# Mixture-of-experts stage of a fused block: tail results of two units sent together, routing and batch border moved

## The chip, the cores and the metric

The kernel runs on one core of one Trainium2 chip. The metric is device time in microseconds (us), from the first to the last instruction and what lies around them; the time of the kernel before is the median of three runs.

## The reference

The function is a block of six layers over two sequences (batches) of 1024 tokens of width 128: a small feed-forward layer, attention, the same feed-forward layer again, a mixture of experts (MoE), a two-way state-space layer (Mamba), and the same MoE again. The change lies in the two MoE passes and in the end of the second feed-forward layer, which runs beside the first of them.

```
router_logits = x @ gate_w.T
expert_weights = softmax(router_logits)            # 8 experts
selected = top_k(expert_weights, 2)
capacity = int(s * 2 / 8 * 1.25)                   # s = 1024 tokens of a batch: 320 slots
count = cumsum(one_hot(selected))                  # place of each token in its expert's slots
dispatch = einsum('bsm,bsec->ebcm', x, dispatch_mask)   # the tokens in their slots
h1 = einsum('ebcm,emh->ebch', dispatch, w1);  h3 = the same with w3       # hidden width 448
expert_out = einsum('ebch,ehm->ebcm', silu(h1) * h3, w2)
final = einsum('ebcm,bsec->bsm', expert_out, combine_mask)
...
x = x + 0.5*ffn(norm(x)); x = x + attn(norm(x)); x = x + 0.5*ffn(norm(x))
x = x + 0.5*moe(norm(x)); x = x + mamba(norm(x)); x = x + 0.5*moe(norm(x))
```

So each batch has 8 experts with 320 slots each.

## The kernel before

**Units and chunks.** A unit is one expert on the 320 slots of one batch. There are 32: units 0 to 7 are batch 0 and 8 to 15 batch 1 of the first MoE (`HALF` = 16, `E_` = 8), 16 to 31 the second MoE. The hidden width of 448 is cut into four chunks (`FCH` = 4), three of 128 and one of 64. Below, (u, c) is chunk c of unit u. For each chunk TensorE (PE) makes h1 and h3 (`hidden`, L1467; L1463 for the chunk of 64), ScalarE (ACT) takes the silu (L1477), VectorE (DVE) multiplies (`gating`, L1492). A chunk's matmuls wait until the gating of the chunk two before it is done; each gating counts one on the semaphore `gated`.

**Way in and way out.** The router's places send every token's row by indirect DMA into slots in HBM (`scatter`, GpSimd (POOL), L1394). The sync engine (SP) loads the slots of a unit into one of three buffers (`load`, L1411 and L1413), PE transposes them into one PSUM bank (`turn`, L1428), and DVE copies them out (`take`, L1438). After the hidden chunks, PE multiplies with w2 (`results_even`, `results_odd`, L1497), ACT keeps the result (`keep`, L1530), PE turns it back through the same bank as `turn` (`turn_back`, L1538), ACT weighs it with the token's probability (`weigh`, L1558), and POOL sends it by indirect DMA to the tokens' rows in HBM (`send`, L1565): per unit three transfers of 128, 128 and 64 rows. `address` on DVE (L1448 to L1451) works out the targets of a unit; it waits until the sends of the unit that had the buffer before (four units earlier) have landed (`y_out`). `fetch` (SP, L1579) reads a batch's rows back once all its sends have landed, and `combine` (DVE, L1586 and L1588) adds them to x.

**Order.** Each engine has its own program, written out by hand with the places of all side work; every engine runs its program in order, and semaphores tie them. Two units share the chunk of 64 (`PAIRED`: u // 2 in the table), and then unit u - 3 is turned back at (u, 0) and unit u - 2 at (u, 2), for odd u; an unpaired unit u is turned back at (u + 2, 0). In the table of before the pair 6, 7 is not in `PAIRED`.

**What surrounds the change.** In units 0 to 5 the second feed-forward layer is finished for the last 512 tokens of batch 1: `ffn.take`, 16 hidden units (`UNITS_AT`: a relu on ACT, L1151, and an addition on DVE, L1173), `ffn.output` on PE (L1184), `ffn.finish` and the norm's statistics on DVE (L1192, L1038, L1041), `invert`, `normalise` (L1081), the norm's turn on PE (L1089) and its copy on ACT (L1096). Then comes the routing of those tokens: `logits` (PE, L1305), `shift` (DVE), `exp` (ACT, with a table load on either side), `pick` (DVE), `counts` (PE, L1315), `put` (DVE, L1383), and eight scatters. Units 8 to 15 need all of batch 1 scattered. At the border (u == 8) PE first ends unit 7 and turns back unit 6, and only then turns unit 8 (`if u == E_`). At (10, 1) and (10, 2) DVE combines batch 0.

## Time and profile before

| | us |
|---|---|
| median of 3 runs (857.21 to 862.16) | 859.68 |
| profiled execution | 861.79 |
| its span, first to last instruction | 860.0 |
| TensorE busy | 733.1 (85%) |
| VectorE / ScalarE / GpSimd busy | 511.5 / 553.5 / 321.7 |
| mean granted TensorE clock | 0.949 of full |

The busy shares are means over stages that differ. The first MoE runs from 331 to 485 us of the span, Mamba to about 709, the second MoE from there to the end. PE is the engine that is busiest in both MoE passes, so a stretch is read there by its length against that of two undisturbed units, and by what PE waits for in it.

### The profile page before, as it was taken

The numbers are of one execution on the slowest core, as the hardware profiler recorded it, in microseconds if no ns is written. First come the engines' busy times: TensorE is split into PE (matmuls) and PEld (weight loads), VectorE is DVE, ScalarE is ACT, GpSimd is POOL, SyncE is SP. The second block draws the span as 40 slices with busy tenths as digits, with TensorE's granted clock in tenths as the row PEclk, the third lists the DMA queues.
The fourth block names the chain that finished last, engine by engine and source line by source line (L and its number), as shares of the span: only waits on it lengthen the run. The fifth ranks groups of instructions, "written<-read, shape, count | busy, mean of one in ns | idle before, by whom it ended". The sixth has DMA issues, their size and how long they took to land.

```text
span 860.0 us, 13671 instructions
## 1 busy us (share of the span) xinstructions
PE 733.1 (85%) x4312; PEld 395.3 (46%) x4312; DVE 511.5 (59%) x1506; ACT 553.5 (64%) x957; POOL 321.7 (37%) x346
## 2 busy tenths in 40 slices
PE   2499999989999987988989798897997958999980
PEld 1332222212133223554555466685776745666650
DVE  7777443205855736752667389797797957533341
ACT  4357997889998973643367775976868623444440
POOL 5070003301000432437123556564674560564343
PEclk9899999999999997998999898998999988899996
DMA  4046924522592211112210010000000010221313
GB/s 129 1 154 186 186 79 87 196 82 69 184 268 68 79 36 31 44 39 64 75 28 22 28 47 2 1 2 1 1 2 1 18 53 18 62 64 52 86 43 94
DMA packets 63372, 57.55 MB, mean 67 GB/s; under 512 B 8260, under 2 KB 51385, under 8 KB 63040
## 3 DMA queue, kind: packets, MB, share of 16 engines
q1 hardware_dynamic: 57888, 47.84, 20.0%
q0 software_dynamic: 5120, 8.68, 3.1%
q8 instruction: 38, 0.62, 0.3%
q14 instruction: 38, 0.31, 0.1%
q10 hardware_dynamic: 288, 0.10, 0.1%
HBM read 28.64 MB, written 29.05 MB: 67 GB/s over the span
## 4 chain that ended last, share of the span: by engine, by line
PE 28%; DVE 11%; issue 7%; POOL 6%; ACT 5%; DMA 2%; POOLq 0%; SPq 0%; DVEq 0%; ACTq 0%
PE ps_main L1467 11%; PE ps_main L1497 7%; PE ps_side L1785 2%; DVE mb_act L1821 2%; POOL moe_slots L1394 2%; PE ps_main L1428 1%; PE ps_main L1463 1%; POOL mb_z L1997 1%; DVE moe_hid L1492 1%; PE ps_main L1853 1%; POOL mb_y_in L1995 1%; PE ps_main L1538 1%; DVE mb_y_in L1985 1%; DMA moe_back<-moe_rows 1%; ACT mb_cut L1841 1%
## 5 line engine op out<-in xcount | busy, mean ns | idle before, releaser
L647 ACT ACTIVATE attn_p<-attn_ps 128x1024 f32<-128x1024 f32 x256 | 241.2, 1047 | 33.7 <-PE attn_ps L662 26.0
L662 PE MATMUL attn_ps<-attn_p,attn_v 128*32 128x512 f32 x1024 | 137.4, 608 | 5.7 <-issue 5.5
L1467 PE MATMUL ps_main<-moe_xsT,moe_w 128*128 128x320 f32 x384 | 130.9, 469 | 11.2 <-DVE moe_hid L1492 6.1
L1477 ACT ACTIVATE moe_act_h<-ps_main 128x320 f32<-128x320 f32 (+1 forms) x128 | 55.1, 433 | 103.8 <-PE ps_main L1467 77.0
L1492 DVE TENSOR_TENSOR moe_hid<-moe_act_h,ps_main 128x320 f32<-128x320 f32 (+1 forms) x128 | 61.9, 485 | 93.8 <-ACT moe_act_h L1477 55.8
L1394 POOL DMA_INDIRECT moe_slots<-rows,moe_scatter_at x64 | 63.9, 998 | 101.6 <-issue 30.2
L640 PE MATMUL attn_ps<-attn_q_rows,attn_k_rows 64*128 64x512 bf16 x448 | 84.0, 387 | 10.9 <-ACT attn_p L647 8.1
L1467 PEld LDWEIGHTS ps_main<-moe_xsT,moe_w 128*128 128x128 f32 x384 | 70.2, 199 | 45.1 <-issue 25.0
L640 PEld LDWEIGHTS attn_ps<-attn_q_rows,attn_k_rows 64*128 64x128 bf16 x448 | 20.4, 93 | 132.8 <-ACT attn_p L647 117.0
L1497 PE MATMUL ps_main<-moe_hid,moe_w 128*128 128x320 f32 (+1 forms) x256 | 74.2, 460 | 3.2 <-DVE moe_hid L1492 3.2
L1565 POOL DMA_INDIRECT moe_rows<-moe_y,moe_dest x48 | 46.1, 961 | 69.6 <-ACT moe_y L1558 47.7
L1821 DVE SCALAR_TENSOR_TENSOR mb_act<-mb_padded,mb_taps,mb_act 128x1024 f32<-128x1024 f32 x48 | 67.8, 1423 | 2.4 <-ACT mb_act L1812 1.8
L1497 PEld LDWEIGHTS ps_main<-moe_hid,moe_w 128*128 128x128 f32 (+1 forms) x256 | 41.7, 193 | 31.9 <-issue 13.3
L1129 POOL TENSOR_TENSOR x_sb<-x_sb,bout_half 128x1024 f32<-128x1024 f32 (+1 forms) x5 | 9.8, 1951 | 107.1 <-issue 63.9
L407 POOL TENSOR_SCALAR attn_parts<-attn_q 128x512 bf16<-128x512 f32 x4 | 2.5, 617 | 119.4 <-DVE attn_q L383 119.4
L1841 ACT ACTIVATE mb_cut<-mb_strict,mb_a 128x128 f32<-128x128 f32 x128 | 40.5, 392 | 2.0 <-DVE mb_a L1773 2.0
L1853 PE MATMUL ps_main<-mb_incl,mb_cut 128*128 128x128 f32 x256 | 38.5, 298 | 3.7 <-ACT mb_e_seg L1877 2.1
L662 PEld LDWEIGHTS attn_ps<-attn_p,attn_v 128*32 128x32 f32 x1024 | 20.7, 108 | 44.2 <-issue 36.5
L1173 DVE SCALAR_TENSOR_TENSOR attn_work<-attn_work,w_sb 128x512 f32<-128x512 f32 (+1 forms) x59 | 39.4, 683 | 1.7 <-ACT attn_work L1151 0.2
L1853 PEld LDWEIGHTS ps_main<-mb_incl,mb_cut 128*128 128x128 f32 x256 | 34.5, 208 | 7.4 <-issue 5.4
L1995 POOL TENSOR_TENSOR mb_y_in<-mb_y_in,mb_y_old 128x256 f32<-128x256 f32 x21 | 24.1, 1146 | 34.5 <-DVE mb_y_in L1985 34.4
L679 DVE COPY attn_mixed<-attn_ps 128x512 f32<-128x512 f32 x16 | 11.0, 689 | 43.0 <-PE attn_ps L662 43.0
(238 smaller groups left out, 1357.9 us busy)
## 6 DMA issues: line engine op xcount, KB each, us to landing
moe_slots<-zeros SPq DMA_DIRECT2D x4, 1380.0 KB, 13.4
attn_q_rows<-attn_q_parts SPq DMA_DIRECT2D x36, 128.0 KB
attn_k_rows<-attn_k_parts SPq DMA_DIRECT2D x36, 128.0 KB
moe_w<-in_w SPq DMA_DIRECT2D x3, 1536.0 KB, 11.6
moe_rows<-zeros SPq DMA_DIRECT2D x4, 1024.0 KB, 15.2
moe_back<-moe_rows SPq DMA_DIRECT2D x16, 256.0 KB, 3.5
attn_q_parts<-attn_parts SPq DMA_DIRECT2D x4, 768.0 KB, 3.8
attn_k_parts<-attn_parts SPq DMA_DIRECT2D x4, 768.0 KB, 5.3
```

Source lines behind the costliest of these rows:

```text
L640: ins = self.core.nc.tensor.matmul(into, self.k_rows[rows, ring, pair, keys], self.q_rows[rows, ring, pair, queries], start=True, stop=True)
L647: self.core.nc.scalar.activation(self.p[:, w % self.PB, :, :].rearrange("p a n -> p (a n)"), self.ps_s[:, w % self.SB, :, :].rearrange("p ...
L662: ins = self.core.nc.tensor.matmul(self.ps_av[32 * i:32 * i + 32, :], self.v[:, b * TPB + kt, HGROUPS * i + m, :], self.p[:, w % self.PB, ...
L1394: nc.gpsimd.indirect_dma_start(self.slots[r], bass.IndirectOffsetOnAxis(self.scatter_at[:, b, k, j:j + 1], 0), self.row_of[:, b * TPB + j, ...
L1467: self.core.nc.tensor.matmul(ps[:, w % 2, 0:CAP], wt[:, e, c * P:(c + 1) * P], self.xsT[:, u % 2, :], start=True, stop=True).then_inc(self ...
L1477: self.core.nc.scalar.activation(self.act_h[into, w % 2, :], self.ps_h1[rows, w % 2, 0:CAP], ACT.Silu).then_inc(self.silu_done, 1)
L1492: self.core.nc.vector.tensor_tensor(self.hid[rows, u % 2, c, :], self.act_h[rows, w % 2, :], bank[rows, w % 2, 0:CAP], ALU.mult)\
L1497: return self.core.nc.tensor.matmul(self.y_bank(u)[:, 0:CAP], self.w2[rows, u % E_, c, :], self.hid[rows, u % 2, c, :], start=start, stop= ...
L1565: self.core.nc.gpsimd.indirect_dma_start(self.rows[u // E_], bass.IndirectOffsetOnAxis(self.dest[0:n, u % self.OUT, s:s + 1], 0), self.y[u ...
L1821: ins = self.core.nc.vector.scalar_tensor_tensor(out, src, tap, out, ALU.mult, ALU.add)
L1841: self.core.nc.scalar.activation(self.cut[:, g % 2, hh, :], self.strict[:, di, :], ACT.Copy, scale=self.a[:, n, di * NH + hh:di * NH + hh ...
L1853: ins = nc.tensor.matmul(self.ps_seg[:, hh * P:(hh + 1) * P], self.cut[:, g % 2, hh, :], self.incl[:, di, :], start=True, stop=True)
```

## The change

- **One transfer for the tails.** An odd unit puts its last 64 rows on partitions 64 to 127, in the buffer of the even unit before it (`slot_rows`, `buffer_of`). An even unit now sends two transfers of 128 rows, an odd unit its own two and then one of 128 rows with the tails of both. `address` writes the targets in two instructions in place of one; `sends_of` counts 48 for even buffers and 32 for odd ones.
- **`address` later.** The targets of unit u - 1 are worked out after the gating of (u, 0), no longer at the end of unit u - 1.
- **Feed-forward and routing earlier in the programs.** `UNITS_AT` ends at (2, 0) in place of (2, 2); `ffn.output` stands at (2, 1) in place of (2, 3); the norm's turn at (3, 1) in place of (3, 3); the logits at (3, 2) in place of (4, 0); the counts at (4, 1) in place of (4, 3).
- **Scatter spaced.** The pairs of scatters wait for gated 19, 21, 23 and 25, no longer 20, 21, 22 and 23, and the send of unit 4 waits for gated 31.
- **The border like any other.** The pair 6, 7 is in `PAIRED`, the block `if u == E_` is gone, and unit 8 is turned at (7, 1).

```diff
-    PAIRED = (0, 1, 2, 4, 5, 6, 8, 9, 10, 11, 12, 13, 14)
+    PAIRED = (0, 1, 2, 3, 4, 5, 6, 8, 9, 10, 11, 12, 13, 14)
...
+    def slot_rows(self, u, s):
+        low = self.REST * (u % 2) if s == self.FULL else 0
+        return slice(low, low + self.CHUNKS[s][1])
+
+    def buffer_of(self, u, s):
+        return (u - u % 2 if s == self.FULL else u) % self.OUT
+
+    def sends_of(self, buffer):
+        return 16 * (self.FULL + 1 - buffer % 2)
...
-            dve.wait_ge(self.y_out[at], 48 * (u // self.OUT))
+            dve.wait_ge(self.y_out[at], self.sends_of(at) * (u // self.OUT))
...
-        nc.vector.tensor_tensor(self.dest[:, at, :], self.second[:, at, :], row[:, :, self.TOKEN], ALU.add).then_inc(self.sent, 1)
+        rows, last = self.slot_rows(u, self.FULL), self.FULL
+        nc.vector.tensor_tensor(self.dest[:, at, 0:last], self.second[:, at, 0:last], row[:, 0:last, self.TOKEN], ALU.add)
+        nc.vector.tensor_tensor(self.dest[rows, self.buffer_of(u, last), last:last + 1], self.second[rows, at, last:last + 1], row[rows, last, self.TOKEN:self.TOKEN + 1],
+                                ALU.add).then_inc(self.sent, 1)
...
-        for s, (c0, n) in enumerate(self.CHUNKS):
-            self.core.nc.gpsimd.indirect_dma_start(self.rows[u // E_], bass.IndirectOffsetOnAxis(self.dest[0:n, u % self.OUT, s:s + 1], 0),
-                                                   self.y[u % self.OUT][0:n, s, :], None, bounds_check=TOPK * T - 1, oob_is_err=False)\
-                .then_inc(self.y_out[u % self.OUT], 16)
+        for s in range(self.FULL + u % 2):
+            at = self.buffer_of(u, s)
+            self.core.nc.gpsimd.indirect_dma_start(self.rows[u // E_], bass.IndirectOffsetOnAxis(self.dest[:, at, s:s + 1], 0),
+                                                   self.y[at][:, s, :], None, bounds_check=TOPK * T - 1, oob_is_err=False)\
+                .then_inc(self.y_out[at], 16)
...
-        UNITS_AT = {(1, 0): (0, 1), (1, 1): (2, 3), (1, 2): (4, 5), (1, 3): (6, 7), (2, 0): (8, 9), (2, 1): (10, 11, 12), (2, 2): (13, 14, 15)}
+        UNITS_AT = {(1, 0): (0, 1, 2), (1, 1): (3, 4, 5, 6), (1, 2): (7, 8, 9), (1, 3): (10, 11, 12), (2, 0): (13, 14, 15)}
...
-                    if u == E_:
-                        moe.results_odd(pe, u - 1, FCH * u)
-                        moe.turn_back(pe, u - 2)
-                        moe.turn(pe, u)
...
-                            if u + 1 < HALF and u + 1 != E_:
+                            if u + 1 < HALF:
                                 moe.turn(pe, u + 1)
...
-                        if u == 4 and c == 3:
+                        if u == 4 and c == 1:
                             moe.counts(pe, 2)
...
                     if u == 2:
                         for n in range(0, TOPK * GROUP, 2):
-                            pool.wait_ge(moe.gated, FCH * 5 + n // 2)
+                            pool.wait_ge(moe.gated, FCH * 4 + 3 + n)
                             moe.scatter(pool, 2, n, n + 2)
+                    if u == 4:
+                        pool.wait_ge(moe.gated, FCH * 7 + 3)
                     moe.send(pool, u)
...
+                        if c == 0 and u:
+                            moe.address(dve, u - 1)
...
-                    moe.address(dve, u)
```

Three places in PE's program show the moves. The names are out<-in and the sizes rows x columns; `moe_w` stands for w1 and w3 (128x320, L1467, now L1484) and for w2 (L1497, now L1514).

The first place is PE in units 3 to 4, around the logits and the counts. Before:

```order
L1305 MATMUL ps_side<-moe_gate,norm_xT 128x8 x4
L1467 MATMUL ps_main<-moe_xsT,moe_w 128x320 x2
L1428 MATMUL ps_main<-ident,moe_xs 128x128 x2
L1428 MATMUL ps_main<-ident,moe_xs 128x64
L1467 MATMUL ps_main<-moe_xsT,moe_w 128x320 x2
L1497 MATMUL ps_main<-moe_hid,moe_w 128x320 x5
L1463 MATMUL ps_main<-moe_xsT,moe_w_rest 128x320
L1315 MATMUL ps_side<-moe_picked,moe_tri 128x32 x5
L1315 MATMUL ps_side<-moe_picked,moe_tri 128x24
L1315 MATMUL ps_side<-moe_picked,moe_tri 128x16
L1315 MATMUL ps_side<-moe_picked,moe_tri 128x8
```

Now:

```order
L1318 MATMUL ps_side<-moe_gate,norm_xT 128x8 x4
L1480 MATMUL ps_main<-moe_xsT,moe_w_rest 128x320
L1484 MATMUL ps_main<-moe_xsT,moe_w 128x320 x4
L1442 MATMUL ps_main<-ident,moe_xs 128x128 x2
L1442 MATMUL ps_main<-ident,moe_xs 128x64
L1328 MATMUL ps_side<-moe_picked,moe_tri 128x32 x5
L1328 MATMUL ps_side<-moe_picked,moe_tri 128x24
L1328 MATMUL ps_side<-moe_picked,moe_tri 128x16
L1328 MATMUL ps_side<-moe_picked,moe_tri 128x8
L1484 MATMUL ps_main<-moe_xsT,moe_w 128x320 x2
L1514 MATMUL ps_main<-moe_hid,moe_w 128x320 x5
L1480 MATMUL ps_main<-moe_xsT,moe_w_rest 128x320
```

The counts stood behind (4, 2), the results of unit 3 (x5) and (4, 3); they now stand ahead of all three.

The second place is PE from (7, 1) to (8, 0), the border. Before:

```order
L1467 MATMUL ps_main<-moe_xsT,moe_w 128x320 x2
L1497 MATMUL ps_main<-moe_hid,moe_w 128x320 x4
L1467 MATMUL ps_main<-moe_xsT,moe_w 128x320 x2
L1538 MATMUL ps_main<-ident,mb_mt 128x128 x2
L1538 MATMUL ps_main<-ident,mb_mt 64x128
L1463 MATMUL ps_main<-moe_xsT,moe_w_rest 128x320
L1497 MATMUL ps_main<-moe_hid,moe_w 128x320 x4
L1538 MATMUL ps_main<-ident,mb_e_seg 128x128 x2
L1538 MATMUL ps_main<-ident,mb_e_seg 64x128
L1428 MATMUL ps_main<-ident,moe_xs 128x128 x2
L1428 MATMUL ps_main<-ident,moe_xs 128x64
L1467 MATMUL ps_main<-moe_xsT,moe_w 128x320 x4
```

Now:

```order
L1484 MATMUL ps_main<-moe_xsT,moe_w 128x320 x2
L1514 MATMUL ps_main<-moe_hid,moe_w 128x320 x3
L1442 MATMUL ps_main<-ident,moe_xs 128x128 x2
L1442 MATMUL ps_main<-ident,moe_xs 128x64
L1484 MATMUL ps_main<-moe_xsT,moe_w 128x320 x2
L1556 MATMUL ps_main<-ident,mb_mt 128x128 x3
L1480 MATMUL ps_main<-moe_xsT,moe_w_rest 128x320
L1484 MATMUL ps_main<-moe_xsT,moe_w 128x320 x4
```

The results of unit 7 (the second x4) and the turn back of unit 6 (from `mb_e_seg`) have left the border, and the turn of unit 8 (`moe_xs`) has moved up to (7, 1).

The third place is PE in unit 9. `mb_e_seg` holds the results of an even unit, `mb_mt` those of an odd one. Before:

```order
L1467 MATMUL ps_main<-moe_xsT,moe_w 128x320 x2
L1538 MATMUL ps_main<-ident,mb_mt 128x128 x2
L1538 MATMUL ps_main<-ident,mb_mt 64x128
L1467 MATMUL ps_main<-moe_xsT,moe_w 128x320 x2
L1497 MATMUL ps_main<-moe_hid,moe_w 128x320 x3
L1428 MATMUL ps_main<-ident,moe_xs 128x128 x2
L1428 MATMUL ps_main<-ident,moe_xs 128x64
L1467 MATMUL ps_main<-moe_xsT,moe_w 128x320 x2
```

Now:

```order
L1484 MATMUL ps_main<-moe_xsT,moe_w 128x320 x2
L1556 MATMUL ps_main<-ident,mb_e_seg 128x128 x2
L1556 MATMUL ps_main<-ident,mb_e_seg 64x128
L1484 MATMUL ps_main<-moe_xsT,moe_w 128x320 x2
L1514 MATMUL ps_main<-moe_hid,moe_w 128x320 x3
L1442 MATMUL ps_main<-ident,moe_xs 128x128 x2
L1442 MATMUL ps_main<-ident,moe_xs 128x64
L1484 MATMUL ps_main<-moe_xsT,moe_w 128x320 x2
L1556 MATMUL ps_main<-ident,mb_mt 128x128 x3
L1480 MATMUL ps_main<-moe_xsT,moe_w_rest 128x320
```

Unit 7 (`mb_mt`) was turned back behind (9, 0); it now follows (9, 2), and unit 6 takes its place.

## Rows read from the trace of the kernel before

**Rows 1.** The page: its first line.
```profile
span 860.0 us, 13671 instructions
```

**Rows 2.** Stretches: start:end length, busy us (instructions) by engine, PEclk, DMA share, GB/s.
```profile
341.90:358.10 16.20, 14.72 (x60) 9.24 (x59) 13.58 (x37) 11.95 (x26) 7.35 (x12) 1.00 0.14 40
...
358.10:376.30 18.20, 15.58 (x78) 10.45 (x77) 12.01 (x60) 8.64 (x20) 5.74 (x6) 1.00 0.13 35
...
376.30:390.60 14.30, 14.04 (x57) 9.01 (x58) 6.51 (x23) 5.73 (x16) 8.05 (x9) 1.00 0.16 47
...
390.60:413.00 22.40, 18.64 (x60) 10.93 (x59) 5.51 (x16) 7.30 (x21) 14.02 (x15) 0.85 0.21 58
...
399.70:411.00 11.30, 9.67 (x26) 5.53 (x26) 1.71 (x6) 2.17 (x6) 7.04 (x8) 0.70 0.17 49
...
520.00:526.00 6.00, 3.70 (x25) 3.34 (x25) 5.79 (x15) 2.09 (x7) 3.88 (x4) 0.80 0.00 0
...
805.10:819.30 14.20, 13.95 (x57) 8.90 (x56) 5.45 (x16) 5.86 (x18) 5.71 (x7) 1.00 0.16 43
```

**Rows 3.** Groups by line, VectorE, 342 to 358: busy us, mean ns, idle before.
```profile
L1173 DVE SCALAR_TENSOR_TENSOR mb_act<-mb_act,w_sb 128x256 f32<-128x256 f32 x15 | 7.2, 481 | 0.9
...
L1492 DVE TENSOR_TENSOR moe_hid<-moe_act_h,ps_main 128x320 f32<-128x320 f32 (+1 forms) x9 | 4.3, 483 | 1.2 <-ACT moe_act_h L1477 0.9 <-PE ps_main L1467 0.2
```

**Rows 4.** TensorE in time order, units 2 to 5: start, us, work, idle before.
```profile
351.81 1.32 PE L1467 MATMUL ps_main<-moe_xsT,moe_w 128*128 128x320 f32 x4 [0.30 <-DVE moe_hid L1492]
...
357.14 1.13 PE L1184 MATMUL ps_side<-wout_sb,mb_act 128*128 128x128 f32 x8 [0.88 <-DVE mb_act L1173]
...
367.22 0.66 PE L1089 MATMUL ps_side<-ident,rows 128*128 128x128 f32 x4 [2.28 <-DVE rows L1081]
...
371.27 1.34 PE L1467 MATMUL ps_main<-moe_xsT,moe_w 128*128 128x320 f32 x4
...
375.88 0.35 PE L1315 MATMUL ps_side<-moe_picked,moe_tri 128*128 128x32 bf16 x8
...
376.31 1.31 PE L1467 MATMUL ps_main<-moe_xsT,moe_w 128*128 128x320 f32 x4
```

**Rows 5.** TensorE in time order, at the batch border.
```profile
399.69 4.03 PE L1497 MATMUL ps_main<-moe_hid,moe_w 64*128 64x320 f32 x8 [1.39 <-DVE moe_hid L1492]
...
406.56 3.69 PE L1467 MATMUL ps_main<-moe_xsT,moe_w 128*128 128x320 f32 x8 [0.58 <-DVE moe_xsT L1438]
```

**Rows 6.** GpSimd, then VectorE, in time order, ahead of the border.
```profile
389.05 0.97 POOL L1394 DMA_INDIRECT moe_slots<-rows,moe_scatter_at  x1 [0.30 <-issue]
...
395.01 0.17 DVE L1448 TENSOR_SCALAR moe_second<-moe_first_slots 128x3 f32<-128x3 f32 x1 [3.27 <-DMA moe_rows<-mb_y,moe_dest]
```

**Rows 7.** From the turn back of unit 7 to unit 11, four engines.
```profile
414.16 0.49 PE L1538 MATMUL ps_main<-ident,mb_mt 128*128 128x128 f32 x3
...
418.88 0.91 POOL L1565 DMA_INDIRECT moe_rows<-mb_y_old,moe_dest  x1 [0.30 <-issue]
...
420.98 2.01 SPq L1579 DMA_DIRECT2D moe_back<-moe_rows  x4
...
424.43 0.69 DVE L1586 TENSOR_TENSOR x_sb<-x_sb,moe_back 128x512 f32<-128x512 f32 x1 [1.26 <-DMA moe_back<-moe_rows]
...
427.69 1.31 PE L1467 MATMUL ps_main<-moe_xsT,moe_w 128*128 128x320 f32 x4 [0.73 <-DVE moe_hid L1492]
```

**Rows 8.** TensorE in time order, units 28 and 29, an undisturbed pair.
```profile
805.14 1.31 PE L1467 MATMUL ps_main<-moe_xsT,moe_w 128*128 128x320 f32 x4
...
812.64 1.24 PE L1467 MATMUL ps_main<-moe_xsT,moe_w 128*128 128x320 f32 x4
...
818.43 0.49 PE L1538 MATMUL ps_main<-ident,mb_mt 128*128 128x128 f32 x3
```

**Rows 9.** GpSimd in time order, the last sends of the kernel.
```profile
843.44 0.91 POOL L1565 DMA_INDIRECT moe_rows<-mb_y,moe_dest  x1 [0.30 <-issue]
...
847.21 0.91 POOL L1565 DMA_INDIRECT moe_rows<-mb_y_old,moe_dest  x1 [0.30 <-issue]
```

59 lines of the change are left out of this document (30 added, 29 removed).

## Prediction

> **What bounds the kernel now.** I read first the stretches of the first MoE pass, then TensorE in time order there, and for each wait the engine that it names. A pair of undisturbed units takes 14.20 us: (28, 0) starts at 805.14, (29, 0) at 812.64, so an even unit has 7.50 and an odd one 6.70, with 13.95 us busy [rows 2, 8]. Units 5 and 6 also take about that, 14.3 [rows 2]. Three stretches are longer. Units 1 and 2 take 16.2, and VectorE is busy for 13.58 of them; units 3 and 4 take 18.2 [rows 2]. There PE waits for the feed-forward chain: 0.88 for the last addition ahead of `ffn.output` and 2.28 for the normalised rows ahead of the norm's turn [rows 4]. The third is the border: from 390.60 to 413.00, units 7 and 8 take 22.4, some 8.2 more than a pair [rows 2]. Part of that is waits (1.39 ahead of unit 7's results [rows 5]), part is clock: from 399.7 to 411.0 the granted clock is 0.70 [rows 2], and eight matmul records take 4.03 us [rows 5]. A mean of 0.70 between full speed and half is 60% of 11.3 us at half, two slow periods of 3.4, each of which loses 1.7.
>
> So the border is worth up to 8 us. Two things decide how much of it stays: what moving the feed-forward and routing chain forward costs, and when batch 0's results come back, since VectorE at (10, 1) already waits 1.26 for them [rows 7].
>
> **The change, part by part.** Times are those of the profiled execution (861.79, its span 860.0 [rows 1]); the median of the runs is 859.68, 2.1 lower, and I add the sum to the median. A measurement of this kernel can tell about 0.5%, 4.3 us, from no change.
>
> *Term A, units 1 to 4: +4.7, and +1.7 for clock.* No instruction of the feed-forward and routing chain goes away; the programs only meet it sooner. How much sooner can it run? The last addition ends when VectorE gets there. VectorE has 15 additions of 0.48 between 342 and 358 with 0.9 idle ahead of them [rows 3], so it is the bound already. In the new order three instructions no longer stand ahead of the last addition (the gatings of (2, 1) and (2, 2) and a copy); at about 0.48 each [rows 3] that is some 1.5 us, and `ffn.output` runs at 355.6 in place of 357.14. But PE meets it ahead of (2, 2), the results of unit 1 and (2, 3), which in the trace took from 351.81 until the wait ended at 357.14 less 0.88, 4.45 us [rows 4]. So PE waits for VectorE there, about 2.5 us. From the output to the norm's turn passed 10.1 us (357.14 to 367.22 [rows 4]). That chain now has two more things in it: the address of unit 2 ahead of `normalise`, and ahead of `invert` a gating (2, 3) that waits for PE's results; I take 11.3, so the turn is at 366.9. From the turn to the counts passed 8.7 (to 375.88 [rows 4]); I take 9.1, as the gating of (3, 3) stands behind ScalarE's two table loads. The counts then run at 376.0, no sooner than before. What stood ahead of them now stands behind: (4, 2), the results of unit 3 and (4, 3), 4.6 us from 371.27 to 375.88 [rows 4]. So (5, 0), at 376.31 before [rows 4], starts at 381.0: +4.7. Were the two links no longer than before, the counts would run at 374.4, and the term would be +3.1. PE waits for about 2.5 us in each of two places. The trace has such waits: from 520 to 526 PE is busy for 3.70 of 6 us, and the mean clock is 0.80 [rows 2]. I count one slow period, 1.7; none and two are the bounds.
>
> *Term B, (5, 0) to (8, 0): -8.4.* Before: 376.31 to 406.56, 30.25 us [rows 4, 5]. Without the border it is a pair and an odd unit, 14.20 + 6.70 = 20.9 [rows 8]. Two waits can be in it. The slots of unit 8: the last two scatters wait for the gating of (6, 0), then take two pitches of 0.97 + 0.30 [rows 6], a landing like a send's (418.88 to 420.98, 2.1) and a read (at most 420.98 to 424.43, 3.45) [rows 7], together 8.1 us. PE reaches the turn of unit 8 about 9.6 us after that gating (the rest of unit 6 and some 4 us of unit 7). So the turn doesn't wait, with 1.5 to spare. The second is the address of unit 6, which waits for the sends ahead of it: before, VectorE stood still for 3.27 [rows 6]. Now the even buffer also needs the tail that goes with unit 3, and the sends of units 2 and 3, five pitches, stand behind the last scatter on GpSimd: I get some 4 us. Behind it on VectorE wait the gating of (7, 1) and the copy of unit 8, for which PE's turn back of unit 5 waits; PE has the even results, the turn and (7, 2) meanwhile, and I leave 0.9 of it. 21.8 in place of 30.25 is -8.4; the bounds are -9.3 (no wait) and -5.4 (the slots late by 3). The send of unit 4 now waits for gated 31 in (7, 2); behind it on GpSimd stand the sends of 4 and 5, five pitches, which land by about 9 us later, and the address of unit 8, which needs them, stands in (9, 0), as late as that or later: nothing.
>
> On splitting, the Trainium skill, Perfetto Trace Analysis, section DMA Optimizations, has two rules that pull apart: batch small transfers, and split transfers so that some may start sooner. The trace bears on the second: the wait of 3.27 is for a whole unit's sends, and by that rule joining tails makes it longer, by which the sum would have the 0.9 above; by the first alone it would have none.
>
> *Term C, (8, 0) to (11, 0): +5.7.* With the pair 6, 7 in `PAIRED`, unit 7 is turned back behind (9, 2), no longer behind (9, 0). In rows 8 that place is 13.3 us after the even unit's start (805.14 to 818.43). From there the chain is fixed: before, turn back at 414.16, last send at 418.88, fetch at 420.98, combine at 424.43, (11, 0) at 427.69, together 13.5 [rows 7]. So (11, 0) comes 26.8 after (8, 0), and before it was 21.1 (406.56 to 427.69 [rows 5, 7]). VectorE, which reaches the combine at about 18, waits 5 us in place of 1.26. PE waits behind it, as gating (10, 2) is queued there. Whatever PE gains ahead of (8, 0), it hands over 5.7 of it here; the bounds are 5 and 6.
>
> *The tails: -1.2.* 96 sends become 80. GpSimd's time for 64 rows (0.91) is near that for 128 (0.97) [rows 6, 9], so each one that goes frees a pitch; but between the ends GpSimd is busy for 5.71 of 14.2 us of a pair [rows 2], so that hides it. At the end nothing does: the last four sends go out in a row from 843.44 to 847.21 [rows 9]; the first of them, unit 30's 64 rows, goes away, and unit 31's three follow that much sooner: -1.2, between -1.3 and 0 (if a landing with twice the rows is slower by as much).
>
> *At nothing:* one more instruction of VectorE in each `address`, hidden as VectorE is busy for 5.45 of 14.2 us in a pair [rows 2] (uncovered in units 1 to 4, at most 0.5); turns back with 128 columns in place of 64 for the odd tails, where three turns take 0.49 [rows 8], so at most 0.08 more for each of 16 units, 1.3 in all on PE, hidden where it waits; the memset of 128 partitions; SP's loads, which wait for `address` and so start a chunk later, take at most 3.45 [rows 7] and are turned most of a unit later.
>
> Sum: 4.7 + 1.7 - 8.4 + 5.7 - 1.2 = +2.5, so 859.7 + 2.5 = 862.2.
>
> **Rivals.**
> *The chain keeps ahead (faster).* If additions and routing run ahead of PE as far as their places moved, the 2.28 of rows 4 goes and nothing takes its place: A is -2.3, no slow period, and -2.3 - 8.4 + 5.7 - 1.2 = -6.2, 853.5. For it: PE waited 2.28 there. Against: VectorE's 13.58 of 16.2 us [rows 2] and a chain with no link removed.
> *The clock (slower).* PE's new waits, two in units 1 to 4 and 5 us ahead of (11, 0), are each followed by half speed, as at the border before [rows 2, 5]; two more periods at 1.7 each make +5.9, 865.6. It decides from the second slow period on. Against: behind (11, 0) PE waits for VectorE anyway. By the Trainium skill, TensorE: Matmul & The Clock Gate, section on the HAM clock gate, the slow clock is the default and activity releases it; the trace agrees with the direction (0.70 behind the border's waits).
> *The slots come late (slower).* If the spaced scatters or their landing take 4.5 us longer than I count, the turn of unit 8 waits 3 us: +5.5, 865.2. Against: the 1.5 us to spare.
>
> **How the numbers follow.** The forecast has 0.53, the chain ahead 0.11, the clock 0.26, the late slots 0.10. The likeliest one's own range is 859 to 864. The range from 857 to 867 leaves out the fast case and little above. Faster by over 0.5% (under 855.4): 0.11, the fast case. Slower (over 864.0): the two slow cases, 0.36. Within: 0.53.
>
> **What would show it.** Right: a wait of 2 us or more ahead of `ffn.output` at (2, 1); the counts at about 376 and (5, 0) at 380 to 383; no wait ahead of the turn of unit 8, with (8, 0) at 402 to 405; VectorE waiting some 5 us for the fetch at (10, 1), and (11, 0) at 429 to 432; 1.2 us less between unit 31's results and the last fetch. Wrong: (5, 0) at 377 or earlier refutes A; a combine without a long wait refutes C; a clock under 1.00 in several stretches between 345 and 385 speaks for the clock.

## The result, and the profile after

The changed kernel is slower: median 871.17 us of ten runs (866.91 to 873.58) against 861.16 of before (855.07 to 862.57); ratio 1.0132, 95% interval 1.0106 to 1.0158. The forecast was 862.2, with 857 to 867 as its range. The profiled execution took 871.1 with a span of 869.3, which is 9.3 more than before [rows 1].

The page's first line, then five stretches of the changed kernel (start:end, length, busy us and instructions of PE, PEld, DVE, ACT, POOL, the granted clock, DMA share, GB/s), as in [rows 2]:

```profile
span 869.3 us, 13671 instructions
```

```profile
358.20:377.40 19.20, 15.41 (x67) 9.95 (x66) 11.02 (x59) 9.41 (x21) 4.93 (x5) 0.96 0.08 23
...
396.60:418.80 22.20, 20.75 (x86) 13.44 (x85) 9.19 (x31) 9.15 (x26) 10.08 (x11) 1.00 0.21 60
...
430.00:440.00 10.00, 7.96 (x21) 5.03 (x22) 8.63 (x38) 3.38 (x8) 1.57 (x2) 0.66 0.07 18
...
717.10:747.10 30.00, 26.49 (x100) 18.88 (x101) 19.25 (x99) 11.12 (x18) 1.97 (x2) 0.73 0.11 25
...
815.90:830.20 14.30, 13.91 (x57) 8.86 (x57) 5.77 (x18) 5.93 (x17) 4.25 (x5) 1.00 0.14 36
```

A granted clock of 1.00 is 2.4 GHz; half clock, 1.2 GHz, is the slow clock of what follows. The border's clock is 1.00 now (0.85 before), but there is a stretch at 0.66 behind the combine that before did not have, and the start of the second MoE is at 0.73, where before had 0.80:

```profile
709.60:739.60 30.00, 26.52 (x108) 18.07 (x109) 21.73 (x118) 11.95 (x20) 3.90 (x4) 0.80 0.10 26
```

TensorE of the changed kernel in time order (start, us, work, idle before it and what ended it):

```profile
355.82 1.74 PE L1184 MATMUL ps_side<-wout_sb,mb_act 128*128 128x128 f32 x8 [2.60 <-DVE mb_act L1173]
...
375.06 1.31 PE L1484 MATMUL ps_main<-moe_xsT,moe_w 128*128 128x320 f32 x4 [2.54 <-issue]
...
377.40 0.36 PE L1328 MATMUL ps_side<-moe_picked,moe_tri 128*128 128x32 bf16 x8 [0.60 <-DVE moe_picked L1372]
...
382.29 1.24 PE L1484 MATMUL ps_main<-moe_xsT,moe_w 128*128 128x320 f32 x4
...
404.44 1.24 PE L1484 MATMUL ps_main<-moe_xsT,moe_w 128*128 128x320 f32 x4
...
417.91 0.49 PE L1556 MATMUL ps_main<-ident,mb_mt 128*128 128x128 f32 x3
...
432.02 2.47 PE L1484 MATMUL ps_main<-moe_xsT,moe_w 128*128 128x320 f32 x4 [5.40 <-DVE moe_hid L1509]
...
453.16 2.62 PE L1514 MATMUL ps_main<-moe_hid,moe_w 64*128 64x320 f32 x10 [1.20 <-DVE moe_hid L1509]
...
817.58 1.31 PE L1484 MATMUL ps_main<-moe_xsT,moe_w 128*128 128x320 f32 x4 [0.39 <-issue]
```

The rows are, in this order: the output at (2, 1), (4, 1), the counts, (5, 0), (8, 0), the turn back of unit 7, (11, 0), the results of unit 11 at (12, 2), and chunk 1 of an even unit of the second MoE. Then, on VectorE, GpSimd and SyncE, the `address` of unit 6 [rows 6] and the chain from unit 7 on, as in [rows 7]:

```profile
402.14 0.17 DVE L1462 TENSOR_SCALAR moe_second<-moe_first_slots 128x3 f32<-128x3 f32 x1 [3.57 <-DMA moe_rows<-mb_y,moe_dest]
...
422.77 0.97 POOL L1585 DMA_INDIRECT moe_rows<-mb_y,moe_dest  x1 [0.30 <-issue]
...
425.06 2.01 SPq L1599 DMA_DIRECT2D moe_back<-moe_rows  x4
...
428.77 0.69 DVE L1606 TENSOR_TENSOR x_sb<-x_sb,moe_back 128x512 f32<-128x512 f32 x1 [5.94 <-DMA moe_back<-moe_rows]
```

Both traces start the stretch alike (unit 1's first chunk at 341.89 and 341.82). Set side by side by the same PE instructions:

| stretch | forecast | by the two traces | lag behind before at its end |
|---|---|---|---|
| A, to (5, 0) | +6.4 | +6.0 | +6.0 |
| B, to (8, 0) | -8.4 | -8.1 | -2.1 |
| C, to (11, 0) | +5.7 | +6.5 | +4.3 |
| (11, 0) to (12, 0) | 0 | +1.5 | +5.8 |
| (12, 0) to (15, 0) | 0 | +1.3 | +7.1 |
| to the second MoE's first turn | 0 | +0.5 | +7.5 |
| from there to (18, 3) | 0 | +2.7 | +10.2 |
| to unit 31's turn back | 0 | +0.7 | +10.8 |
| to the end | -1.2 | -1.5 | +9.3 |

In this execution the three large terms hold within 0.8. What the forecast lacked is in the five rows that it had at zero: 1.46, 1.26, 0.45, 2.66 and 0.66, 6.5 together.

### The profile page after: what moved, and what is told of

It is laid out like the page before. It is cut to its first block, busy times and chain, and to the rows that moved or that the text cites. A ratio compares the mean times of both kernels' runs of the same rounds, so it can differ in the third digit from the quotient of the medians.

```text
span 869.3 us, 13671 instructions
## 1 busy us (share of the span) xinstructions
PE 737.6 (85%) x4312; PEld 399.6 (46%) x4312; DVE 515.2 (59%) x1538; ACT 555.8 (64%) x957; POOL 309.3 (36%) x330
## 4 chain that ended last, share of the span: by engine, by line
PE 32%; DVE 10%; issue 6%; ACT 6%; POOL 5%; DMA 2%; SPq 0%; POOLq 0%; DVEq 0%; ACTq 0%
PE ps_main L1484 12%; PE ps_main L1514 7%; PE ps_side L1805 3%; DVE mb_act L1841 2%; PE ps_main L1480 1%; PE ps_main L1442 1%; POOL moe_slots L1407 1%; PE ps_main L1873 1%; POOL mb_z L2017 1%; PE ps_main L1556 1%; POOL mb_y_in L2015 1%; DVE moe_hid L1509 1%; DMA moe_back<-moe_rows 1%; POOL mb_h_dec L1959 1%; DVE mb_y_in L2005 1%
## 5 line engine op out<-in xcount | busy, mean ns | idle before, releaser
L647 ACT ACTIVATE attn_p<-attn_ps 128x1024 f32<-128x1024 f32 x256 | 241.2, 1047 | 33.7 <-PE attn_ps L662 26.0
L1484 PE MATMUL ps_main<-moe_xsT,moe_w 128*128 128x320 f32 x384 | 134.6, 478 | 18.6 <-DVE moe_hid L1509 11.3
L1484 PEld LDWEIGHTS ps_main<-moe_xsT,moe_w 128*128 128x128 f32 x384 | 72.3, 205 | 53.9 <-issue 34.8
L1514 PE MATMUL ps_main<-moe_hid,moe_w 128*128 128x320 f32 (+1 forms) x256 | 72.3, 454 | 2.8 <-DVE moe_hid L1509 2.8
L1585 POOL DMA_INDIRECT moe_rows<-moe_y,moe_dest x40 | 39.7, 992 | 85.7 <-ACT moe_y L1577 61.2
L1514 PEld LDWEIGHTS ps_main<-moe_hid,moe_w 128*128 128x128 f32 (+1 forms) x256 | 41.1, 191 | 31.3 <-issue 13.7
L1585 POOL DMA_INDIRECT moe_rows<-mb_y,moe_dest x24 | 23.8, 991 | 38.5 <-ACT mb_y L1577 24.9
```

The lines of the kernel that those rows point to most:

```text
L647: self.core.nc.scalar.activation(self.p[:, w % self.PB, :, :].rearrange("p a n -> p (a n)"), self.ps_s[:, w % self.SB, :, :].rearrange("p ...
L1484: self.core.nc.tensor.matmul(ps[:, w % 2, 0:CAP], wt[:, e, c * P:(c + 1) * P], self.xsT[:, u % 2, :], start=True, stop=True).then_inc(self ...
L1514: return self.core.nc.tensor.matmul(self.y_bank(u)[:, 0:CAP], self.w2[rows, u % E_, c, :], self.hid[rows, u % 2, c, :], start=start, stop= ...
L1585: self.core.nc.gpsimd.indirect_dma_start(self.rows[u // E_], bass.IndirectOffsetOnAxis(self.dest[:, at, s:s + 1], 0), self.y[at][:, s, :], ...
```

## The experiments

Theory after the comparison: PE meets a chain that is no shorter (A), the border's gain is handed over at the combine (C), and behind these come small delays and slow clock that the sum had at nothing. Rivals: the tails, or the moved `address`, made A's and C's terms; or the slow clock has nothing to do with the change. Ratios are to the kernel before on the same chip, with 95% intervals; the last two columns come from one profiled execution each.

| kernel | ratio | first turn of the second MoE to (18, 3), us | clock in the 30 us from that turn |
|---|---|---|---|
| before / changed / changed again | 1 / 1.0132 / 1.0122 | 30.96 / 33.62 / 33.66 | 0.80 / 0.73 / 0.73 |
| tails alone | 1.0133 (1.0092 to 1.0174) | 29.49 | 0.85 |
| border alone | 1.0006 (0.998 to 1.0033) | 29.76 | 0.84 |
| chain alone | 1.0086 (1.006 to 1.0112) | 29.61 | 0.85 |
| address alone | 1.0003 (0.9971 to 1.0035) | 33.14 | 0.73 |
| changed, three sends | 1.0029 (0.9999 to 1.0058) | 29.57 | 0.85 |
| changed, tails exchanged | 1.0058 (1.0031 to 1.0085) | 30.28 | 0.83 |
| changed, old chain | 1.0056 (1.0033 to 1.0079) | 30.04 | 0.89 |
| changed, 6 and 7 turned back two chunks sooner | 1.0094 (1.0064 to 1.0125) | 29.68 | 0.85 |
| changed, 6 and 7 not paired | 1.0049 (1.0019 to 1.0078) | 32.99 | 0.73 |
| before, border, 6 and 7 not paired | 0.9955 and 0.994 | 30.81 and 29.44 | 0.80 and 0.86 |
| the same with exchanged tails and moved address | 0.9979 (0.9953 to 1.0006) | 30.26 | 0.84 |
| changed, transposes in the waits | 1.0131 (1.0087 to 1.0175) | 29.82 | 0.84 |
| changed, matmuls in the waits | 1.0075 (1.0049 to 1.0101) | 27.41 | 1.00 |
| before, border, 6 and 7 not paired, transposes | 0.9976 (0.9949 to 1.0004) | 28.50 | 0.93 |
| before, border, 6 and 7 not paired, matmuls | 0.9902 (0.9879 to 0.9926) | 29.02 | 0.89 |

### Each part alone

**Tails alone.** The kernel before with `slot_rows`, `buffer_of`, `sends_of` and what calls them, all places as before.

> The kernel before with the joined tails alone: the border, the order of the feed-forward and routing chain and the place of address are those of before. Theory (the copy of an odd unit's 64 rows, which now stands on partitions 64 to 127, ends 0.14 later, and the next chunk of PE waits for it): the gap ahead of chunk 1 of the even units is 0.39 in place of 0.25, so a pair takes 14.34, +0.14 for each of some 14 pairs, +2.0; the joined last transfers give back 1.2 to 1.5; together about +0.6 against the kernel before (ratio 1.000 to 1.002). Rival (the 0.14 comes from the moved address, as its four instructions now stand between two gatings): pairs of 14.20, gaps of 0.25, and the 1.2 to 1.5 stand alone, ratio 0.998 to 0.999.

Measured 1.0133 (872.18): neither. VectorE's wait in the `address` of unit 6, and PE behind it:

```profile
399.58 0.17 DVE L1462 TENSOR_SCALAR moe_second<-moe_first_slots 128x3 f32<-128x3 f32 x1 [5.95 <-DMA moe_rows<-mb_y,moe_dest]
```

```profile
400.74 2.17 PE L1484 MATMUL ps_main<-moe_xsT,moe_w 128*128 128x320 f32 x4 [3.27 <-DVE moe_hid L1509]
```

The wait was 3.27 [rows 6] and PE's 0.54. The even buffer is free only when unit 3's sends, too, have landed, and in the old order that stands ahead of unit 7's gatings. PE's 2.7 more and the half clock behind it (the four records take 2.17, no longer 1.31) make 4.0 from (5, 0) to unit 7's last chunk; the gaps of 0.39 are there too. Another 5.9 come from unit 8's last chunk to (13, 0): at the combine the fetch takes 4.95 to land in place of 3.45, and half clock follows there and in unit 12; why the fetch is slower stays open. And 3.2 come already in units 1 to 4, where PE runs at half clock behind the wait ahead of the norm's turn (2.36; in before the same wait, 2.28, has full clock behind it). So this trace doesn't show that all of the loss comes from the tails. By the Trainium skill, Perfetto Trace Analysis, section DMA Optimizations, splitting transfers may let some start sooner. This run goes the same way: an even unit's tail now leaves only with the odd unit's, and VectorE's wait for the buffer is 2.7 longer.

**Border alone.** The pair 6, 7 in `PAIRED`, the block `if u == E_` gone:

```diff
-                    if u == E_:
-                        moe.results_odd(pe, u - 1, FCH * u)
...
-                            if u + 1 < HALF and u + 1 != E_:
+                            if u + 1 < HALF:
```

> The kernel before with the batch border as any other alone: unit 7 paired and turned back behind (9, 2); tails, chain and address as before. Theory (the border's gain is real and handed over at the combine): (8, 0) comes 6 to 8 sooner, VectorE waits some 5 for the fetch at (10, 1), and a slow period of 1.4 to 1.7 follows it, so units 5 to 12 together gain between 0 and 2: ratio 0.997 to 1.001. Rival (the wait at the combine is there only because units 1 to 4 were longer): 6 to 8 sooner at (8, 0) and at (11, 0) too, ratio 0.990 to 0.993.

Measured 1.0006, as the theory has it: unit 8's last chunk is 7.0 sooner, unit 11's only 0.95. Where it goes, on VectorE and on PE:

```profile
422.07 0.69 DVE L1586 TENSOR_TENSOR x_sb<-x_sb,moe_back 128x512 f32<-128x512 f32 x1 [5.84 <-DMA moe_back<-moe_rows]
```

```profile
425.32 2.47 PE L1467 MATMUL ps_main<-moe_xsT,moe_w 128*128 128x320 f32 x4 [5.30 <-DVE moe_hid L1492]
```

The combine's wait of 1.26 [rows 7] is 5.84, with nothing else changed, and the chunk behind it runs at half clock (2.47 in place of 1.31).

**Chain alone.** `UNITS_AT` and the places of output, turn, logits, counts and `put` as changed, with the scatters' waits.

> The kernel before with the feed-forward and routing chain at its new places alone (and the scatters' waits that go with them); border, tails and address as before. Theory (PE meets a chain that is no shorter): (5, 0) starts 5 to 6 later than in before, with one wait of 2 to 3 ahead of the output at (2, 1) and one of about as much in unit 4; at the border up to 3 come back, as the scatters are done sooner relative to PE; ratio 1.003 to 1.007. Rival (the moved address and the longer address in units 1 to 4 made most of the 6): (5, 0) only 2 to 3 later, ratio 0.999 to 1.002.

Measured 1.0086, above the theory's interval. (5, 0) stands at 386.65, and this execution's unit 1 at 2.05 later than before: 8.3 net, 6.3 of them already at (2, 3), ahead of which the output now stands, the rest mostly clock (the results of unit 3 take 3.78 in place of 2.62). The waits are where the forecast put them, 2.36 ahead of the output and 2.40 ahead of (4, 1). The rival falls: no tail and no `address` is moved here.

**Address alone.**

```diff
                         moe.gating(dve, u, [c])
+                        if c == 0 and u:
+                            moe.address(dve, u - 1)
...
-                    moe.address(dve, u)
...
```

The second MoE has the same edit.

> The kernel before with address alone moved from the end of a unit to behind the first gating of the next. Theory (in units 12 and 14 VectorE has the step sizes and convolutions of the next stage too, and address now stands ahead of the gating that unit 11's and unit 13's results wait for): the waits of PE at (12, 2) and (14, 2) grow by some 0.6 each, +1.3 by (15, 0); the pairs of the second MoE stay at 14.20 with gaps of 0.25; units 1 to 4 within 0.5; ratio 1.000 to 1.003. Rival (the moved address is the whole difference between the sum of the parts and the changed kernel, in the pairs as well): gaps of 0.39, pairs of 14.34, ratio 1.003 to 1.006.

Measured 1.0003; pairs stay at 14.20 with gaps of 0.25. The two places of the theory, PE ahead of the results of units 11 and 13:

```profile
446.04 4.93 PE L1497 MATMUL ps_main<-moe_hid,moe_w 64*128 64x320 f32 x10 [0.90 <-DVE moe_hid L1492]
...
468.71 2.62 PE L1497 MATMUL ps_main<-moe_hid,moe_w 64*128 64x320 f32 x10 [0.57 <-DVE moe_hid L1492]
```

Before has 0.55 and 0.24 there, so 0.35 and 0.33 more; the changed kernel, whose `address` has four instructions, has 1.20 and 0.86, 1.3 more in all. So about half of that is due to the place. The joined tails make the other half: the changed kernel with three sends again, below, has 0.90 and 0.57 there too.

### Parts taken out of the change

**Three sends again.** The changed kernel without the tails' edits.

> The changed kernel with three sends for each unit, as before; chain, border, address and scatters as changed. Theory (joined tails cost much only with the old border, where the address of unit 6 stands ahead of everything; without it PE has other work): pairs of 14.20 in place of 14.34 (about -0.9 over the second MoE and -0.5 in the first), the end 1.2 to 1.5 later, (8, 0) within 1 of the changed kernel; 0 to 1 less than the changed kernel, ratio 1.009 to 1.013. Rival (the joined tails are most of the loss, as in the kernel with these alone, 1.0133): 5 or more less than the changed kernel, ratio 1.001 to 1.006.

Measured 1.0029: some 8 less than the changed kernel, the rival's number. Its trace does not show where 8 would come from. The wait in the `address` of unit 6 falls from 3.57 to 1.00, and PE's at the turn back of unit 5, 0.95, is all that it can give; the pairs are 14.20 again, units 12 to 15 take 0.6 less, the end 1.4 more, and the start of the second MoE takes 29.57 in place of 33.62. The profiled execution (870.49, near the highest of ten, 861.81 to 870.79) is only 3.9 shorter than the changed kernel's from unit 1 on. So the gain that the trace shows is no more than the clock at a place that the edit doesn't touch, and what makes the rest of the 8 is open.

**Tails exchanged.**

```diff
-        low = self.REST * (u % 2) if s == self.FULL else 0
+        low = self.REST * (1 - u % 2) if s == self.FULL else 0
...
```

The memset that clears unused rows moves with it.

> The changed kernel with the places of the tails exchanged: the even unit's 64 rows on partitions 64 to 127, the odd unit's on 0 to 63. Theory (the copy on partitions 64 to 127 ends 0.14 later; in an odd unit that delays the 64-row silu that chunk 1 of the next even unit waits for, in an even unit ScalarE has room behind it): the gap ahead of chunk 1 of the even units is 0.25 again and a pair takes 14.20; 1 to 2 less than the changed kernel, ratio 1.010 to 1.013. Rival (the copy is late because it goes into another unit's buffer than the two ahead of it, which is as before the odd unit's): gap 0.39 and pairs of 14.34.

The trace decides for the theory: on PE the gap is 0.25, on ScalarE an odd unit's three scaled copies take 0.87 again:

```profile
816.62 1.32 PE L1484 MATMUL ps_main<-moe_xsT,moe_w 128*128 128x320 f32 x4 [0.25 <-issue]
```

```profile
814.68 0.87 ACT L1577 ACTIVATE moe_y<-ps_main,moe_weight 128x128 f32<-128x128 f32 x3 [0.43 <-PE ps_main L1556]
```

The changed kernel's three took longer:

```profile
815.50 1.01 ACT L1577 ACTIVATE moe_y<-ps_main,moe_weight 128x128 f32<-128x128 f32 x3 [0.43 <-PE ps_main L1556]
```

With the tails exchanged, the even units' three copies take as long:

```profile
809.96 1.01 ACT L1577 ACTIVATE moe_y<-ps_main,moe_weight 128x128 f32<-128x128 f32 x3 [0.18 <-PE ps_main L1556]
```

So the copy of 64 rows on partitions 64 to 127 that follows two on all 128 is 0.14 late, and in an odd unit the silu, the gating and PE's next chunk behind it, once a pair; in an even unit PE doesn't wait for it. By the time, 1.0058, the edit wins 5.5 to 6.4 us, more than the 1 to 2 that this explains; again the start of the second MoE is shorter (30.28).

**The old chain.** The changed kernel with the feed-forward and routing order and the scatters' waits of before.

> The changed kernel with the feed-forward and routing chain, and the scatters' waits, back at the places of before; tails, border and address as changed. Theory (the moved chain costs the 6 that were seen at (5, 0), and PE keeps them to the end): (5, 0) some 6 sooner than in the changed kernel, (8, 0) 5 to 6 sooner, as the last scatters still come in time, and 5 to 7 less at the end: ratio 1.002 to 1.006. Rival (what is won ahead of the border is lost in the wait for unit 8's slots or at the combine): ratio over 1.008.

Measured 1.0056. Unit 4's last chunk is 5.6 sooner, but unit 8's only 2.2: with PE early, the wait at the turn back of unit 5 is 2.86 in place of 0.95, behind the `address` of unit 6, and the clock falls there. So a part of A's 6 hides the tails' wait in the changed kernel.

### The place of unit 7's turn back

**Turned back two chunks sooner.** Units 6 and 7 at (8, 3) and (9, 0) in the changed kernel.

```diff
+        if u // 2 == 4:
+            return {(8, 3): 6, (9, 0): 7}.get((u, c))
```

> The changed kernel with units 6 and 7 turned back at (8, 3) and (9, 0) in place of (9, 0) and (9, 2); all else as changed. Theory (the turn back of unit 7 sets the last send, the fetch and the combine): the last send of unit 7 comes some 4 sooner, VectorE's wait of 5.94 at (10, 1) falls to about 1.5, (11, 0) comes 4 to 4.5 sooner and the slow period behind it (1.4) goes: 5 to 6 less than the changed kernel, ratio to the kernel before 1.004 to 1.008. Rival (the transfers behind it, not the turn back, set the fetch): the wait stays above 4 and the ratio at 1.012 to 1.015.

Measured 1.0094 (1.0064 to 1.0125), between the two: VectorE still waits 3.58 at (10, 1). The last of five sends in a row goes out 5.5 after the turn back (4.7 before), and the fetch's issue takes 3.52, no longer 2.01.

**Not paired.** Unit 7's results come out in (8, 0):

```diff
+                        if (u, c) == (E_, 0):
+                            moe.results_odd(pe, u - 1, FCH * u)
...
+        if u in (E_, E_ + 1):
+            return {(E_, 0): E_ - 2, (E_, 2): E_ - 1}.get((u, c))
```

On the kernel before with the border as any other:

> The kernel before with the batch border as any other, but units 6 and 7 not paired: unit 6 is turned back in (8, 0), unit 7's results come out in (8, 0) and are turned back at (8, 2), some 5 sooner than by the pair's place; tails, chain and address as before. Theory (what the border gives is lost only to the combine's wait, and that to the place of unit 7's turn back): 6 to 7 sooner at the last chunk of unit 8, a wait of at most 1.5 of VectorE at (10, 1), 5 to 6.5 sooner at (11, 0), no slow period behind it; ratio 0.991 to 0.995. Rival (the fetch takes as long as the changed kernel's whenever the loads and sends of the next batch run beside it): the wait stays above 3, ratio 0.996 to 1.000.

Measured 0.9955 (0.993 to 0.9981), the first of these that is faster than before. VectorE and PE at the combine:

```profile
420.20 0.69 DVE L1588 TENSOR_TENSOR x_sb<-x_sb,moe_back 128x512 f32<-128x512 f32 x1 [0.48 <-DMA moe_back<-moe_rows]
```

```profile
423.46 1.31 PE L1467 MATMUL ps_main<-moe_xsT,moe_w 128*128 128x320 f32 x4
```

The waits of 5.84 and 5.30 that the border alone had are gone; what follows is a wait of 1.93 ahead of (11, 1) and one chunk at half clock (2.37), which the theory did not have. In a second profile of this kernel the wait is 1.48, as before, and the chunk takes 1.31. So the place of the turn back sets the wait, as it said. On the changed kernel:

> The changed kernel with units 6 and 7 not paired, unit 7's results out in (8, 0) and turned back at (8, 2); all else as changed. Theory (as the same edit on the kernel before showed, the place of unit 7's turn back sets the combine): VectorE waits at most 1.5 at (10, 1) in place of 5.94, (11, 0) is 4 to 5 sooner than in the changed kernel, ratio 1.004 to 1.008. Rival (the joined tails, five sends in a row behind the last scatter, set the combine in the changed kernel): the wait stays above 3, ratio 1.009 to 1.013.

Measured 1.0049; unit 11's last chunk is 4.4 sooner than in the changed kernel when the 2.7 is taken off by which this execution was late from the start. And with exchanged tails and the moved `address` besides:

> The kernel before with the border as any other and units 6 and 7 not paired (0.9955), and with it the joined tails with exchanged places and the moved address; chain as before. Theory (the tails give 1.2 to 1.5 at the end, the address takes 0.7 to 1.3 in units 12 and 14, the pairs are 14.20): the same as without them, 0.993 to 0.998. Rival (the joined tails cost 3 to 5 by the wait of an address for sends of two units): 0.999 to 1.002.

Measured 0.9979 (0.9953 to 1.0006): the tails, in their better place, add nothing.

### The slow clock at the second MoE

**The changed kernel again**, and **everything later by 1.7** (ten transposes ahead of the turn of unit 14):

> The changed kernel once more, for a second profile and more times. In its first profile the start of the second MoE (711 to 748) had seven slow periods of 3.41 where the kernel before had five, which is 2.7 of the loss. Theory (where the slow periods fall there changes from run to run, and the change has no part in it): this profile has four to six there, the rest of the milestones as in the first within 1 (pairs of 14.34, wait of 5 to 6 at (10, 1)). Rival (the changed kernel always has seven there, by something that it does): seven again, and the mean clock of its runs is 0.945 again where that of before is 0.951.

> The changed kernel with ten transposes of the identity ahead of the turn of unit 14, which only make everything behind it 1.7 later. Theory (the seven slow periods at the second MoE's start, in both profiles of the changed kernel, are an accident of where the waits fall, as the kernels around it with the same waits have four or five): other than seven there, and so 1.7 less the 1.7 to 3.4 won: ratio 1.009 to 1.013. Rival (something in the changed kernel makes them seven): seven again and the full 1.7 later: ratio 1.014 to 1.016.

The first gave 871.82 (1.0122) and 33.66 us from the first turn to (18, 3), the same as the first profile; the second also 1.0122, so that the shift's 1.7 does not show in the time, and 33.58. The kernel with the `address` alone moved has 33.14 there too, but the changed kernel with one part otherwise has 29.6 to 30.3 in four cases out of five. Nor does one kernel always have one value: the unpaired kernel on the kernel before has 30.81 in one execution and 29.44 in another.

The traces do show what goes with the loss. Half clock begins ahead of the first turn, in the changed kernel 6.2 us ahead of it (717.36), in the kernel before 5.3 (709.86):

```profile
711.20:724.80 13.60, 8.00 (x25) 6.21 (x26) 3.88 (x18) 2.02 (x3) 2.42 (x4) 0.50 0.19 49
```

```profile
704.60:714.80 10.20, 4.94 (x15) 3.55 (x16) 3.13 (x16) 2.02 (x3) 0.91 (x2) 0.50 0.24 60
```

Of the sixteen traces with nothing put into these waits, the five that take 33.0 to 33.7 have this moment 6.2 to 7.1 ahead of the first turn; the other eleven, 29.4 to 31.0, have it at 4.7 to 5.6 or at 7.3 to 8.2. What sets the moment, and whether the change does, is not shown.

Elsewhere the two executions of the changed kernel differ. In the second, half clock also follows PE's wait of 2.54 ahead of (4, 1), and the results of unit 3 take 3.97 in place of 2.62:

```profile
380.36 3.97 PE L1514 MATMUL ps_main<-moe_hid,moe_w 64*128 64x320 f32 x10
```

With it (5, 0) comes 8.6 later against unit 1 than before, in place of 6.0; behind (11, 0) this execution has 1.2 less, and from unit 15 to the second MoE 1.3 less.

**Transposes in PE's waits** ahead of the first turn, in the changed kernel and in the best one so far (the kernel before with the new border, 6 and 7 not paired):

```diff
+                for g, n in ((N - 2, 10), (N - 1, 2), (None, 8)):
+                    for _ in range(n):
+                        nc.tensor.transpose(moe.ps_t[:, 0:P], core.ident[:], core.ident[:])
```

> The changed kernel with 20 transposes of the identity, whose results nobody reads, put into PE's three waits ahead of the second MoE (10, 2 and 8 of them, at most 3.4 us in the first). Theory (the slow periods from 711 on follow PE's idle time there, 3.47, 0.90 and 2.90): with PE busy in them at least two of the first four go, the second MoE's unit 18 is 2 to 4 sooner relative to its first turn, ratio 1.005 to 1.009 where the changed kernel has 1.012 to 1.013. Rival (the slow periods there don't come from this idle time): the same seven, and the transposes that run over the waits add up to 0.5: ratio 1.011 to 1.014.

> The kernel before with the border as any other and units 6 and 7 not paired (0.9955), with the same 20 transposes in PE's waits ahead of the second MoE. Theory (idle time brings the slow periods there, five in that kernel): two to three of them go, 2 to 4 less than without the transposes, ratio 0.991 to 0.994. Rival (not this idle time): 0.995 to 0.997.

Measured 1.0131 and 0.9976: no gain in the times. The first one's profile is of its lowest run (867.05 of 867.05 to 873.86), so its 0.84 cannot be set against that median. The transposes also fill only a part of the waits: of 3.47, 0.90 and 2.90 they leave 2.04, 0.99 and 1.38 idle.

**Plain matmuls in the same waits** (18, 3 and 10, `nc.tensor.matmul` of the identity with itself), again on both, with the best kernel once more beside them:

> The changed kernel with 31 plain matmuls of the identity with itself (18, 3 and 10), whose results nobody reads, in PE's three waits ahead of the second MoE, where the earlier run had 20 transposes. Theory (the slow periods there follow PE's idle time, and transposes don't stand for work to the clock as matmuls do): the granted clock over the 30 us from the second MoE's first turn is above 0.85 in place of 0.73, and the time is 2 to 4 less than the changed kernel's, ratio 1.007 to 1.010. Rival (not this idle time, or what is won here is lost elsewhere): ratio 1.011 to 1.014, as with the transposes.

> The kernel before with the border as any other and units 6 and 7 not paired, once more, for a second measurement and beside the run with matmuls in the waits. Theory (what was measured, 0.9955, is an effect and not chance): ratio 0.993 to 0.998. Rival: 0.998 to 1.002.

> The same best kernel with the 31 plain matmuls in PE's waits ahead of the second MoE. Theory (idle time brings the slow periods there): two of its five slow periods go, 2 to 4 less than without, ratio 0.990 to 0.994. Rival (no effect): 0.994 to 0.998, as without.

Measured 1.0075 (1.0049 to 1.0101), 0.994 (0.9915 to 0.9964) and 0.9902 (0.9879 to 0.9926). The start of the second MoE of the first, and what PE does ahead of its first turn:

```profile
719.50:749.50 30.00, 24.73 (x127) 17.25 (x128) 22.34 (x121) 13.13 (x23) 4.48 (x5) 1.00 0.13 32
```

```profile
711.06 4.26 PE L2212 MATMUL ps_main<-ident 128*128 128x128 f32 x36
...
716.27 2.48 PE L2212 MATMUL ps_main<-ident 128*128 128x128 f32 x20
...
719.84 0.64 PE L1442 MATMUL ps_main<-ident,moe_xs 128*128 128x128 f32 x3 [1.10 <-DMA moe_xs<-moe_slots]
```

The clock is 1.00 (2.4 GHz) all through the 30 us, the way to (18, 3) takes 27.41 in place of 33.62, and the turn's three records 0.64 in place of 0.99. This profile, too, is of its kernel's lowest run (868.14 of 868.14 to 870.49). The last kernel's profile, of its highest run, still has two stretches of half clock (0.89 in the 30 us). From the first wait to (18, 3) the two traces have half clock for 0 and 6.8 us, where the sixteen without filling have 13.7 to 23.9. So PE's idle time there has a part in the slow clock, and matmuls in it, with results that nobody reads, keep most of it away. By the Trainium skill, TensorE: Matmul & The Clock Gate, Part 4: PE-mode transpose, transposes do not bring on the full clock. The times go that way (1.0131 with transposes, 1.0075 with matmuls), but the 31 matmuls also fill the first two waits wholly, so these runs don't tell the kind of work from its amount. The last kernel, 854.7 us, is the best one found: 1.0% under before, and some 2% under the changed kernel. Against the best kernel without matmuls, 857.25 on the same chip, the intervals overlap.

## Why the prediction was wrong

- **A's waits held, its clock did not.** +6.0 for +6.4 in the first profile: the wait ahead of the output is 2.60 (forecast 2.5), the counts are at 377.40 (376.0 forecast, and 1.7 for clock), (5, 0) at 382.29 (380 to 383). But that execution was the luckiest. From unit 1's first chunk to (5, 0), the nine other traces with the chain at its new places have 7.7 to 8.7 more than before, as half clock there lasts longer than one period, in eight of them behind the wait ahead of (4, 1). The forecast's upper bound was 8.1.
- **B held.** -8.1 for -8.4; no wait ahead of the turn of unit 8, the `address` of unit 6 waits 3.57 (some 4), and 0.95 of it reaches PE (0.9). What B did not see is that this was luck of the combination: with the old border the wait costs PE 4.0 with the clock behind it, with the old chain 2.86.
- **C held, 0.8 short.** 27.6 for 26.8: the turn back behind (8, 0), the last send, the fetch and the combine each came 0.1 to 0.3 later behind the one ahead of it than in [rows 7, 8].
- **The clock was mis-sized.** This is the step that failed: "I count one slow period, 1.7", in units 1 to 4, and nothing for the clock elsewhere. That one came, at 356. Behind (11, 0) slow clock took 1.5 more: the reason given against it, "PE waits for VectorE anyway", holds for (11, 0) alone. From there to (11, 1) pass 3.1 us in both kernels, as the wait of 1.48 that before has ahead of (11, 1) goes into the slow chunk. But (11, 1) and the results behind it are slow too (2.47 and 2.12, before 1.32 and 1.78), and there PE waits for nothing. And 2.7 more came at the start of the second MoE, which the sum left out altogether. So the term came to 5.8 in the first profile (1.7, 1.5 and 2.7), not 1.7. In the second it is at least as large, with 2.5 more in units 1 to 4 and 1.2 less behind (11, 0). The rival of the clock (865.6) had the mechanism, but too small a size: it counted 3.4 more where 4.1 came, and 2.7 of these at a place that it did not name.
- **"At nothing" was wrong in two places.** The turn back with 128 columns was looked at, but not the copy behind it: on partitions 64 to 127 it is 0.14 late in every pair, uncovered on PE, and with it unit 31's turn back is 0.7 later against (18, 3) than before. And `address` was weighed in pairs and in units 1 to 4, not in units 12 to 15, where VectorE also has the next stage's convolutions: +1.3, about half of it by the place and half by the joined tails.
- **The tails' gain held at the end, -1.5 for -1.2**, but as a part of the whole they cost more than they give by the times (1.0029 with three sends again).
- **The other rivals fell.** The chain does not keep ahead, and the slots are not late.

The rows at nothing (6.5), C (+0.75), B (+0.3), A (-0.4) and the tails (-0.3) add 6.8 to the forecast's 2.5: the 9.3 that the spans show.

**What stays open.** Why the changed kernel has 2.7 more slow clock at the second MoE than before was not settled. PE's waits there did not grow (3.47, 0.90 and 2.90 us; before 3.46, 1.10 and 3.69). Taking out the tails, exchanging them, restoring the chain or turning 6 and 7 back sooner goes with less of it, leaving units 6 and 7 unpaired or shifting all by 1.7 does not; one profile of each kernel can't tell the edit from where half clock happened to begin. Taking out the tails, exchanging them, restoring the chain and leaving 6 and 7 unpaired each give 5 to 9 us alone, which together is far more than the loss; slow clock that comes or goes with any edit may be a part of the reason, but that is not shown.

## What to carry to other kernels

A wait that goes from a place is not won until the next thing that everyone waits for comes sooner too: here the border's 8 us could only stay if unit 7's results went out earlier, and one edit of that kind turned 1.0006 into 0.9955. One trace is one execution: the first profile had the chain's term at +6.0, nine others at 7.7 to 8.7. Each new wait of TensorE of some us wants a price for the slow clock behind it, wherever it lies in the program; in a sum, a stage that the change doesn't touch is not at nothing if the waits ahead of it bring slow clock. Where such a wait can't be removed, plain matmuls with unused results in it are cheap to try.
